# GpSimd instead of VectorE subtracts the high part of du, between its products for scans 13 and 14

### What is the reference?

```python
def _ssm_scan(u, delta, A, B_ssm, C_ssm):         # 256 channels, 16 states
    def step(h, inp):
        dt_t, u_t, B_t, C_t = inp
        dA = jnp.exp(dt_t[:, :, None] * A[None])
        dBu = (dt_t * u_t)[:, :, None] * B_t[:, None, :]
        h = dA * h + dBu
        y_t = jnp.sum(h * C_t[:, None, :], axis=-1)
        return (h, y_t)
    ...

delta = jax.nn.softplus(dt_raw @ dt_proj_w.T + dt_proj_b)
A = -jnp.exp(A_log.astype(jnp.float32))
y = _ssm_scan(x_conv, delta, A, B_ssm, C_ssm)
y = y + x_conv * D_skip
y = y * _silu(z)
out = y @ out_proj_w.T
```

### Which lines change?

For the next chunk's first half (chunks 1 to 7), VectorE no longer computes the low part. GpSimd computes it in step 14, in its own order between the product for scan 13 and the product for scan 14. It waits for ScalarE's high part before, and the wait for the low part ahead of product 14 is dropped; the wait for the diagonal of pair 3 stays. Chunk 0's first half and all second halves stay on VectorE.

```diff
@@ vector_done (GpSimd's waits ahead of product k) @@
                     if k == 13:
                         pool.wait_ge(s_diag, PAIRS * (i + 1) + 3)
                     if k == 14:
-                        pool.wait_ge(s_low, 2 * (i + 1) + 1)
                         pool.wait_ge(s_diag, PAIRS * (i + 1) + 4)
@@ GpSimd, turn, ahead of the product @@
+                    if prepare and k == 14:
+
+                        pool.wait_ge(s_high, 2 * (i + 1) + 1)
+                        pool.tensor_tensor(du_parts[:, :, :, 1, :], du[:, :].rearrange("p (k q t) -> p k q t", q=2, t=BLK),
+                                           du_parts[:, :, :, 0, :], ALU.subtract).then_inc(s_low, 1)
                     if scan and not by_vector(i, k):
                         pool.wait_ge(s_scan, 2 * (i * STEPS + k + 1))
                         vector_done(i, k, prepare, finish, route)
@@ VectorE, prepare_part @@
-                if k == 14.5:
+                if k == 14.5 and known(j, 1):
                     low_part(j, 0)
```

### Where does the old version spend its time?

The page is one execution under the profiler, slowest core; times in us unless marked ns, Lnnn a source line. Parts: engine busy times, 40 slices in busy tenths (PEclk is TensorE's granted clock), DMA queues, the critical chain, the costliest instruction groups (busy, mean ns, idle before and its releaser), DMA issues.

```text
span 1044.2 us, 25143 instructions
## 1 busy us (share of the span) xinstructions
PE 740.4 (71%) x9124; PEld 631.6 (60%) x9124; DVE 919.9 (88%) x1409; ACT 655.4 (63%) x910; POOL 678.7 (65%) x291
## 2 busy tenths in 40 slices
PE   3458577777877597678677777776675740999995
PEld 1156465566666465666566566555665720999995
DVE  2499999999999999999999999999999944688884
ACT  4778587877686689658876877687653330333332
POOL 1067667665886697669766965786688353366665
PEclk9669879886988898869877988999798885899998
DMA  2400230042115113411340143114201736444542
GB/s 63 167 4 19 83 102 21 3 162 62 44 64 160 43 52 65 159 42 58 83 158 29 55 127 98 36 48 154 70 24 38 204 103 206 124 128 134 142 130 64
DMA packets 77438, 92.11 MB, mean 88 GB/s; under 512 B 8016, under 2 KB 62624, under 8 KB 77344
## 3 DMA queue, kind: packets, MB, share of 16 engines
q1 hardware_dynamic: 70944, 73.38, 23.6%
q0 software_dynamic: 6400, 17.34, 4.5%
HBM read 65.74 MB, written 20.76 MB: 83 GB/s over the span
## 4 chain that ended last, share of the span: by engine, by line
DVE 37%; PE 15%; issue 13%; ACT 4%; DMA 3%; SPq 2%; DVEq 2%; POOL 2%; ACTq 0%; POOLq 0%
DVE h L1072 28%; PE y L1443 4%; PE drive L1430 3%; PE y L1369 3%; DVE late_w L919 2%; ACT decay L663 1%; POOL sorted_d L553 1%; DMA h<-mod_rows_d 1%; DVE e_dt L932 1%; DMA decay<-sorted_d 1%; PE drive L1350 1%; PE side L1230 1%; SPq L477 1%; PE side L1418 1%; SPq L483 1%
## 5 line engine op out<-in xcount | busy, mean ns | idle before, releaser
L601 POOL TENSOR_TENSOR h<-h,c_rep 128x2048 f32<-128x2048 f32 x125 | 510.6, 4085 | 256.9 <-DVE h L1072 86.9
L1072 DVE TENSOR_TENSOR_SCAN h<-decay,drive 128x512 f32<-128x512 f32 x512 | 580.8, 1200 | 24.4 <-PE drive L1350 21.9
L663 ACT ACTIVATE decay<-dt,a_neg 128x1024 f32<-128x1024 bf16 x256 | 279.1, 1144 | 68.4 <-DVE h L1072 68.2
L1369 PE MATMUL y<-ident_f,h 128*128 128x128 f32 x2048 | 311.1, 317 | 4.2 <-POOL h L601 2.8
L1369 PEld LDWEIGHTS y<-ident_f,h 128*128 128x128 f32 x2048 | 287.5, 168 | 13.9 <-issue 3.8
L1350 PE MATMUL drive<-late_w,duT 64*128 64x64 bf16 x4096 | 108.4, 201 | 160.8 <-DVE h L1072 153.5
L1350 PEld LDWEIGHTS drive<-late_w,duT 64*128 64x128 bf16 x4096 | 81.7, 101 | 201.9 <-DVE h L1072 164.4
L623 POOL DMA_INDIRECT out<-h2T,ids x72 | 90.1, 1251 | 65.5 <-DVE h2T L1172 48.8
L866 ACT ACTIVATE u<-drive 128x512 f32<-128x512 f32 x72 | 43.0, 598 | 84.7 <-PE drive L1430 79.9
L553 POOL DMA_INDIRECT sorted_d<-h,slot_i x64 | 68.0, 1063 | 35.7 <-DMA h<-mod_rows_d 13.5
L1430 PE MATMUL drive<-decay,c_rep 128*128 128x128 f32 x576 | 69.4, 280 | 0.7 <-ACT decay L857 0.7
(11 more groups left out here) (157 smaller groups left out, 841.9 us busy)
## 6 DMA issues: line engine op xcount, KB each, us to landing
c_rep<-c_rows_d SPq DMA_DIRECT2D x64, 512.0 KB, 7.8
decay<-sorted_d SPq DMA_DIRECT2D x72, 128.0 KB
decay<-sorted_d SPq DMA_DIRECT2D x72, 64.5 KB
x_sb<-x_in SPq DMA_DIRECT2D x9, 512.0 KB, 4.0
x<-x_in SPq DMA_DIRECT2D x8, 512.0 KB, 5.8
h<-x SPq DMA_DIRECT2D x8, 512.0 KB, 3.5
h<-mod_rows_d SPq DMA_DIRECT2D x16, 256.0 KB, 11.1
late_w<-w_fc_in SPq DMA_DIRECT2D x8, 256.0 KB, 5.9
```

The costliest lines, as they stand in the source:

```text
L601: pool.tensor_tensor(hk, hk, c_rep[:, pair, :, :], ALU.mult).then_inc(s_hc, 1)
L663: last = act.activation(decay[:, DECAY_SLOT[k], s, :], dt[:, half, :], ACT.Exp, scale=a_neg[:, half, 2 * pair + s:2 * pair + s + 1])
L1072: last = dve.tensor_tensor_scan(h[:, k % H_RING, s, t0], decay[:, DECAY_SLOT[k], s, t0], pairs[:, :, s], 0.0, ALU.mult, ALU.add)
L1369: last = pe.matmul(y[:, b, q * P:(q + 1) * P], h[:, k % H_RING, s, t0:t0 + P], ident_f[:, :], start=first and q == 0, stop=final and q == ...
```

### How long did it take before?

| | |
|---|---|
| time, median of 3 runs | 1048.15 us (1046.63 to 1048.24) |
| time of the profiled execution | 1046.08 us, of which the profile spans 1044.2 us |
| VectorE (DVE) busy | 919.9 us, 88% |
| GpSimd (POOL) busy | 678.7 us, 65% |
| TensorE (PE) busy | 740.4 us, 71% |
| ScalarE (ACT) busy | 655.4 us, 63% |
| scans, 512 of 512 elements | 580.8 us, 1200 ns each |
| products of GpSimd, 125 of 2048 elements | 510.6 us, 4085 ns each |

### Did it help?

Change in run time: +0.31%.

The changed kernel took 1050.79 us (median of 12 runs), the kernel before 1047.43 us (median of 12 runs beside it): ratio 1.0031, 95% interval 1.0022 to 1.0040. The change made it 3.4 us slower. The profiled execution took 1051.33 us, with a span of 1049.6 us.

A forecast was written before the change was run, and what follows sets the result against it. The prediction took VectorE to set the pace where the change acts; a diagonal locked out by GpSimd's subtraction shifts scan 15 by 0.8 us, 7 x 0.8 = 5.6 us slower, giving 1053.6 us, range 1049.5 to 1058.5.

The forecast's parts named there:

- A later product 14: Experiments' rival, GpSimd's order: 2.13 us more there delays product 14 and du's transposes, costing the 3.4 us; no chance given.
- VectorE sets the pace there: Chunk loop, around scan 14: VectorE's rows show no idle time; a step is four scans (4.55 us) plus VectorE's work behind.
- would save 1.2 us per turn if nothing else moved: VectorE, 7 turns of the chunk loop: taking away the 1.20 us subtraction would save 8.4 us.
- 0.3 us in steady turns: Ahead of scan 15: router's matmuls hold back logits' copy and drive, limiting the saving to some 0.3 us per turn.
- GpSimd starts the subtraction right behind product 13, 0.3 us ahead of scan 14's end: GpSimd, step 14: product 13 ends at 529.13, scan 14 at 529.42; subtraction runs from 529.1 to 531.2.
- an estimate of 2.04 us by the product's rate: GpSimd's subtraction: 1024 elements take 2.04 us, by the product's 4.09 us for 2048 elements.
- VectorE's operation is locked out, not slowed: Diagonal's product behind scan 14: two SBUF inputs, so it waits for GpSimd's subtraction, ending about 531.9 instead of 531.14.
- The shift of scan 15 by 0.8 us per turn, 5.6 us in all: Behind the held diagonal: scan 15, product 14 and all behind them shift 0.8 us; seven turns make 5.6 us slower.

### Why was the prediction right, with one term too large?

**The cause.** The change made the kernel 3.4 us slower (ratio 1.0031, 1.0022 to 1.0040) because the diagonal that VectorE builds behind scan 14 reads two tensors in SBUF and is held until GpSimd's subtraction has ended. In seven turns the diagonals took 15.9 us, where subtraction and diagonal together had taken 12.6 us of VectorE: 3.3 us more. When VectorE did three statistics with one input in SBUF in the diagonal's place, 0.65 us long (the diagonal itself is left out), the loss was gone: 1044.8 us with the subtraction on GpSimd, 1046.97 us with it on VectorE, beside 1047.74 us for the kernel before. A later product 14, which the longer order of GpSimd brings with it, isn't the cause: that order was unchanged there.

**VectorE sets the pace there, and would save 1.2 us per turn if nothing else moved, or 0.3 us in steady turns.** That VectorE sets the pace held in most turns. In some it waits for TensorE ahead of scan 14, up to 0.65 us, in both kernels. The 0.3 us was too small. It came from one turn, in which the router's matmuls, which hold back the copy of the logits and scan 15's drive, took 2.40 us; in most turns they take 1.95 us. With the statistics in the diagonal's place, scan 15 started 0.7 us sooner behind scan 14 in three turns, and 0.9 to 1.1 us in the other four, than in the kernel with the statistics and the subtraction on VectorE. Part of it was given back ahead of the next chunk's first scan, which then waited longer for TensorE. The prediction's sum for the loss doesn't use this term.

**GpSimd starts the subtraction right behind product 13, 0.3 us ahead of scan 14's end.** It did: product 13 and scan 14 start together behind the same diagonal, so the collision is built in. The subtraction took 2.13 us, against an estimate of 2.04 us by the product's rate.

**VectorE's operation is locked out, not slowed.** This was read from one row of the kernel before, an 8-element operation that took 8.28 us beside two GpSimd products, and it held. Whether the diagonal had stood beside the subtraction for 1.87 us, for 0.91 us (subtraction cut to half its columns, 1.16 us long) or for 0.18 us (another turn of that kernel), it ended 0.54 to 0.55 us behind the subtraction's end. In the row of 8.28 us, VectorE's operation is recorded as starting 0.15 us ahead of the first product, and was held over both; so the recorded start doesn't tell which of the two is served first. In this change it didn't matter, as the subtraction started 0.2 to 1.0 us ahead of the diagonal in all seven turns. By the Trainium skill, "SBUF — State Buffer", section "Who interferes with whom", a VectorE instruction with two SBUF inputs contends with a GpSimd instruction that reads SBUF, and one with at most one such input outside certain modes does not. The trace agrees on both sides: diagonals of 2.28 to 2.49 us in five of seven turns, and three statistics in 0.65 us inside a subtraction.

**The shift of scan 15 by 0.8 us per turn, 5.6 us in all.** This is the term that was mis-sized. (Its own addition, 531.2 + 0.1 + 0.67, gives 531.97 and not 531.9, which makes 0.83 us per turn and 5.8 us in all.) Two things made the measured shift smaller. First, the prediction counted 0.1 us and the diagonal's whole 0.67 us behind the subtraction's end; measured are 0.55 us there, so a full hold costs 0.62 to 0.69 us per turn, 4.6 us in seven. Second, it took all turns as equal to the one read. In three of seven, waits for TensorE of various lengths ahead of scan 14 let product 13 start up to 0.57 us before the scan; the subtraction then ended sooner behind the scan's end, and the diagonals took 2.28, 1.70 and 2.10 us instead of 2.42 to 2.49. That is the rest, down to 3.3 us. Those waits aren't themselves a loss of the change: ahead of scan 14 they sum to 0.95 us over the seven turns of the changed kernel, and to 0.90 us in the kernel before.

**Not a way out: moving the diagonal.** With the subtraction on GpSimd and the diagonal built behind scan 13 instead, nothing was held behind scan 14, and the time was 1047.37 us, ratio 1.0001 (0.9990 to 1.0011) to before. Product 13, subtraction and product 14 make 4.09 + 2.13 + 4.09 = 10.3 us of GpSimd without a gap, and in one turn product 14 ended 0.8 us behind scan 15, where two more diagonals stand: the two took 2.02 us instead of 1.27. By the page before, GpSimd is busy for only 65% of the span, but in this place its time is taken out of VectorE's.

### What carries over to other kernels?

Before work goes from VectorE to an idle GpSimd, look at what VectorE does in the time in which it will run there: in this case the operations with two inputs in SBUF waited for GpSimd's end (a diagonal 2.42 us instead of 0.67), and the scans, which read the drive from PSUM, the statistics and the gating, which have one input in SBUF, didn't (4.55, 0.65 and 0.42 us). Count the held time, from the moment VectorE arrives to the end of GpSimd's work, and compare it with what was taken away; here the held diagonal took 2.27 us per turn (15.9 us in seven), where subtraction and diagonal together had taken 1.80 us. A single absurdly long instruction in the profile, such as 8 elements in 8.28 us where the other 16 of its line take some 0.16 us, is the sign of such a lock to look for.

### What did the runs show of the hardware?

A held instruction didn't pay its whole duration after the release: the diagonal takes 0.67 us alone, and ended 0.55 and 0.54 us behind the subtraction's end, after 1.87 us and after 0.91 us of waiting. What was held and what wasn't differ in where the inputs lie, and not in their count or type: a bf16 product of one tensor in PSUM and one in SBUF took 0.41 to 0.42 us wholly inside a product of GpSimd. And an idle wait upstream, for TensorE ahead of a scan, shortened a hold downstream, because it let GpSimd get ahead: with 0.65 us of waiting the diagonal took 1.70 us, without it 2.42 us. Turns of one loop that look alike differed so by 0.8 us in the same instruction.
